# A mixture-of-experts decoder layer: a larger early table of expert jobs, rows gathered two jobs ahead, and new orders of work

**Trace summary.** The page is one execution under the profiler, slowest core; times in us unless marked ns, Lnnn a source line. Parts: engine busy times, 40 slices in busy tenths (PEclk is TensorE's granted clock), DMA queues, the critical chain, the costliest instruction groups (busy, mean ns, idle before and its releaser), DMA issues. The chain is left out here.

```text
span 250.1 us, 9539 instructions
## 1 busy us (share of the span) xinstructions
PE 220.4 (88%) x3357; PEld 184.2 (74%) x3360; DVE 187.4 (75%) x794; ACT 148.9 (60%) x349; POOL 128.1 (51%) x200
## 2 busy tenths in 40 slices
PE   8889999999999999999999998877998899899600
PEld 2677877887877877877877865556998799899500
DVE  2657677889889889888787986888795877667323
ACT  2365767877877877877877876525433355555300
POOL 1112213414536746847745455767477777656620
PEclk9999999999999999999999999985899999999955
DMA  7896999400000000000000000067766988776556
GB/s 221 242 346 265 413 409 405 185 3 4 3 25 14 11 26 16 11 24 19 24 11 16 12 13 26 24 202 229 211 193 201 268 277 239 237 253 205 181 174 171
DMA packets 24526, 36.31 MB, mean 145 GB/s; under 512 B 3726, under 2 KB 14225, under 8 KB 24224
## 3 DMA queue, kind: packets, MB, share of 16 engines
q1 hardware_dynamic: 20272, 29.98, 36.6%
q0 software_dynamic: 2272, 4.27, 4.9%
q10 hardware_dynamic: 1936, 1.46, 1.9%
HBM read 21.26 MB, written 14.89 MB: 145 GB/s over the span
## 5 line engine op out<-in xcount | busy, mean ns | idle before, releaser
L1918 POOL TENSOR_TENSOR rstd<-var,cst 128x1 f32<-128x1 f32 (+1 forms) x32 | 20.8, 650 | 69.0 <-DVE var L1316 49.4
L2019 POOL DMA_INDIRECT results<-y_sb,meta x39 | 38.8, 994 | 16.2 <-DVE xw_sb L1689 7.8
L506 PE MATMUL six<-gT_sb,gu_sb 128*128 128x128 f32 x312 | 44.2, 289 | 0.5 <-ACT gT_sb L983 0.4
L506 PEld LDWEIGHTS six<-gT_sb,gu_sb 128*128 128x128 f32 x312 | 40.1, 202 | 1.0 <-issue 0.6
L1977 POOL DMA_INDIRECT slots<-pay,slot_i x32 | 34.2, 1070 | 9.6 <-issue 5.6
L1103 ACT ACTIVATE jsilu<-six 128x256 f32<-128x256 f32 x39 | 15.0, 384 | 19.4 <-PE six L506 18.8
L506 PE MATMUL six<-downT_sb,hidT 128*128 x156 | 24.2, 282 | 1.6 <-DVE hidT L1672 1.5
L1672 DVE TENSOR_TENSOR hidT<-jsilu,six 128x256 f32<-128x256 f32 x39 | 16.2, 417 | 11.1 <-PE six L506 9.2
L1029 ACT ACTIVATE etanh<-six,xscale 128x1024 f32<-128x1024 f32 x16 | 17.8, 1114 | 8.5 <-PE six L506 8.5
L506 PEld LDWEIGHTS six<-downT_sb,hidT 128*128 128x128 f32 x156 | 20.7, 195 | 2.5 <-issue 2.3
L506 PEld LDWEIGHTS six<-wo_sb,oT_sb 128*128 128x128 f32 x128 | 15.5, 191 | 6.5 <-issue 6.5
(11 more groups left out here) (157 smaller groups left out, 526.6 us busy)
## 6 DMA issues: line engine op xcount, KB each, us to landing
gu_sb<-in_guT SPq DMA_DIRECT2D x39, 256.0 KB
slots<-empty_sb SPq DMA_DIRECT2D x16, 528.0 KB, 5.9
g_sb<-slots SPq DMA_DIRECT2D x39, 66.0 KB
ctxT_all<-in_ctxT SPq DMA_DIRECT2D x1, 1024.0 KB, 9.6
downT_sb<-in_downT SPq DMA_DIRECT2D x1, 1024.0 KB, 8.7
y_all<-results SPq DMA_DIRECT2D x4, 256.0 KB, 3.6
x_all<-in_x SPq DMA_DIRECT2D x2, 320.0 KB, 3.7
results<-y_sb,meta POOLq DMA_INDIRECT x39
```

Source lines behind the costliest of these rows:

```text
L506: return pe.matmul(o, lhsT=l, rhs=r, start=start, stop=stop, **kw)
L1918: nc.gpsimd.tensor_tensor(dst, src, half[:, 0:dst.shape[1]], ALU.pow).then_inc(semaphore, 1)
L2019: nc.gpsimd.indirect_dma_start(results, bass.IndirectOffsetOnAxis(meta[j % (2 * RING)][:, 0:1].bitcast(I32), 0), y_sb[k][:, :], None, boun ...
```

**Old kernel.**

| what | value |
|---|---|
| time, median of 3 (range) | 251.58 us (251.04 to 251.79) |
| the profiled execution: its own time, its span | 251.89 us, 250.1 us |
| PE busy, share of the span | 220.4 us (88%) |
| DVE busy, share | 187.4 us (75%) |
| ACT busy, share | 148.9 us (60%) |
| POOL busy, share | 128.1 us (51%) |
| early table copied (chain of waits, `early`, L1591) | 160.93 us |
| first gather of rows issued (chain of waits, SPq L466) | 162.27 us |
| last scatter of tiles 10 and 11 starts (timeline of GpSimd, L1977) | 168.05 us |
| first `gate_up` starts, last `down` starts (timeline of PE) | 166.35 us, 234.94 us |
| mean of a job's Silu, L1103, 39 of them | 384 ns |

**Computes.**

```python
x = x + attention(layernorm(x))                # 8 heads of 64, causal, RMS norm inside
x = x + cross_attention(layernorm(x), ctx)     # 16 heads of 8, tanh-clipped logits
xf = (layernorm(x) * gamma + beta).reshape(2048, 128)
probs = softmax(xf @ router_w.T)               # 8 experts
top_p, top_i = top_k(probs, 2)                 # each token goes to two experts
for e in range(8):
    xe = xf * gate_of(e)                       # zero where e was not chosen
    g, u = split(xe @ gate_up_w[e].T)          # 256 each
    out += (silu(g) * u) @ down_w[e].T
x = x + out
```

**Modification.** The early table counts tiles 0 to 11 (`total_b` of tiles 0 to 9 plus `both_b` of tiles 10 and 11) and holds 17 jobs; the first gather waits for 192 counts on both scatter semaphores, that is, for the pair of tiles 10 and 11 as well. `load_job` is split into `load_rows` and `load_weights`; rows have a ring of eight buffers and are issued two jobs ahead of the weights. Ten more warming matmuls (128x512, bf16) stand before the first job. The lists of all engines are laid anew. The lists of VectorE and the later part of TensorE's are left out here.

```diff
-EARLY = 13
-EARLY_TILES = 10
-EARLY_LANES = 16
+EARLY = 17
+EARLY_TILES = 12
+EARLY_LANES = 32
+LAID = 10
...
-            def load_job(j):
-
-                k = j % RING
+            def load_rows(j):
                 if j == 0:
                     sp.wait_ge(early_ready, 1)
                     sp.wait_ge(scattered[0], EARLY_SENT[0])
@@ -461,10 +461,15 @@
                 if (j if j < EARLY else j - EARLY) % LOOK == 0:
                     settle(sp)
                     look_up(j)
-                after(sp, rows_ready, j - RING)
+                k = j % ROW_RING
+                after(sp, rows_ready, j - ROW_RING)
+                sp.dma_start(g_sb[k][:, :], slots[bass.ds(starts[j], P), :]).then_inc(l_job[k], 16)
+            def load_weights(j):
+                k = j % RING
+                after(sp, gu_done, j - RING)
                 at_row = starts.pop(j)
-                sp.dma_start(g_sb[k][:, :], slots[bass.ds(at_row, P), :]).then_inc(l_job[k], 16)
-                after(sp, gu_done, j - RING)
                 x = (at_row >> CAP_BITS) - (at_row >> (CAP_BITS + E_BITS))
                 x = nc.s_assert_within(
                     x, 0, E - 1, skip_runtime_bounds_check_because="of the starts, those past the "
@@ -472,25 +477,53 @@
                 sp.dma_start(gu_sb[k][:, :], guT[:, bass.ds(x, 1), :].rearrange("p a f -> p (a f)")
                              ).then_inc(l_gu[k], 16)
 
...
+            load_rows(0)
+            load_weights(0)
+            load_rows(1)
+            load_rows(2)
+            load_rows(3)
+            load_weights(1)
+            load_rows(4)
+            load_weights(2)
...
             for i in range(FULL, JOBS - 1):
-                load_job(i + 1)
+                if i + 3 < JOBS:
+                    load_rows(i + 3)
+                load_weights(i + 1)
...
             def count_early():
 
-                after(pe, total_ready, EARLY_TILES - 1)
+                after(pe, total_ready, EARLY_TILES - 3)
                 after(pe, x2_ready, 12)
                 after(pe, logit_ready, 11)
+                after(pe, both_ready, EARLY_TILES - 1)
                 mm(early_count_ps, ones_b, total_b[:, 0], stop=False)
-                mm(early_count_ps, ones_b, total_b[:, 1], start=False)
+                mm(early_count_ps, ones_b, total_b[:, 1], start=False, stop=False)
+                mm(early_count_ps, ones_b, both_b[:, 0], start=False, stop=False)
+                mm(early_count_ps, ones_b, both_b[:, 1], start=False)
 
             def turn_early_table():
...
-            cross_project(14)
+            keep_warm(6, ko_bank)
             turn_early_table()
-            keep_warm(6, ko_bank)
             cross_attend(15)
             turn_xn(14)
             pe.wait_ge(early_ready, 1)
             rank(12)
+            keep_warm(1, idle_bank)
             turn_a(15)
             route(14)
+            keep_warm(2, idle_bank)
             cross_project(15)
+            keep_warm(3, idle_bank)
+            keep_warm(4, idle_bank)
             turn_g(0)
             gate_up(0)
+            turn_g(1)
             turn_xn(15)
-            turn_g(1)
+            turn_g(2)
             route(15)
             gate_up(1)
-            turn_g(2)
-            down(0)
             turn_g(3)
             gate_up(2)
+            turn_g(4)
+            down(0)
+            down(1)
+            gate_up(3)
+            down(2)
...
             cross_exp(15)
             turn_xn(14)
             turn_a(15)
-            carry(13)
+            router_exp(14)
             turn_g(0)
-            router_exp(14)
+            turn_g(1)
             turn_xn(15)
-            turn_g(1)
+            turn_g(2)
+            gate(0)
             router_exp(15)
-            gate(0)
-            turn_g(2)
             gate(1)
             turn_g(3)
+            turn_g(4)
             gate(2)
-            turn_g(4)
+            gate(3)
...
+            scatter(8, 2)
+            scatter(8, 1)
+            values(15)
             x2_power(12)
+            scatter(8, 3)
             line(12)
-            scatter(8, 2)
             x1_power(14)
-            values(15)
-            scatter(8, 1)
-            scatter(8, 3)
+            scatter(8, 0)
             x2_power(13)
+            fill_rows(10)
+            scatter(10, 0)
             x1_power(15)
-            fill_rows(10)
-            scatter(8, 0)
-            scatter(10, 0)
+            scatter(10, 3)
+            scatter(10, 1)
+            scatter(10, 2)
             x2_power(14)
             line(13)
+            line(14)
             fill_rows(12)
-            scatter(10, 3)
-            scatter(10, 1)
             x2_power(15)
-            scatter(10, 2)
+            line(15)
             scatter(12, 1)
             scatter(12, 3)
-            fill_rows(14)
-            line(14)
             scatter(12, 0)
             scatter(12, 2)
+            fill_rows(14)
+            send(0)
+            send(1)
             scatter(14, 0)
+            send(2)
             scatter(14, 2)
             scatter(14, 1)
             scatter(14, 3)
-            send(0)
-            send(1)
-            send(2)
             send(3)
             send(4)
-            line(15)
...
 RING = 6
+ROW_RING = 8
 LOOK = 3
-FULL = 15
-EARLY_SENT = (192, 128)
+FULL = 19
+BY_ACT = 13
+EARLY_SENT = (192, 192)
 
```

More of the change, by code:

```diff
@@ L299, in decoder_layer @@
         early_step, early_done, early_ready = sem("early_step"), sem("early_done"), sem("early_ready")
-        l_job = [sem(f"l_job{k}") for k in range(RING)]
+        l_job = [sem(f"l_job{k}") for k in range(ROW_RING)]
         l_gu = [sem(f"l_gu{k}") for k in range(RING)]
@@ L312, in decoder_layer @@
         gu_sb = [sb(f"gu_sb{k}", [P, 2 * F]) for k in range(RING)]
-        g_sb = [sb(f"g_sb{k}", [P, ROW]) for k in range(RING)]
+        g_sb = [sb(f"g_sb{k}", [P, ROW]) for k in range(ROW_RING)]
         gT_sb = [sb(f"gT_sb{k}", [P, P]) for k in range(3)]
@@ L324, in decoder_layer @@
         early_count_ps = few_bank[:, 288:288 + E]
-        early_table_ps = few_bank[0:1, 304:336]
+        early_table_ps = few_bank[0:1, 304:304 + 2 * EARLY_LANES]
         counts = sb("counts", [P, E])
@@ L473, in load_job @@
                              ).then_inc(l_gu[k], 16)
[L475 to L490, removed]
+            load_rows(0)
[6 more added lines that the diff above has]
+            load_weights(2)
+            load_rows(5)
+            load_weights(3)
+            load_rows(6)
+            load_weights(4)
+            load_rows(7)
+            load_weights(5)
+            load_rows(8)
+            load_weights(6)
+            load_rows(9)
+            load_weights(7)
+            load_rows(10)
+            load_weights(8)
+            load_rows(11)
+            load_weights(9)
+            load_rows(12)
+            load_weights(10)
+            load_rows(13)
+            load_weights(11)
+            load_rows(14)
+            load_weights(12)
+            load_rows(15)
+            load_weights(13)
+            load_rows(16)
+            load_weights(14)
+            load_weights(15)
+            load_weights(16)
+            load_rows(17)
+            load_weights(17)
+            load_rows(18)
+            load_rows(19)
+            load_weights(18)
+            load_rows(20)
+            load_rows(21)
+            load_weights(19)
             for i in range(FULL, JOBS - 1):
-                load_job(i + 1)
+                if i + 3 < JOBS:
+                    load_rows(i + 3)
+                load_weights(i + 1)
             load_results(sp, mybir.EngineType.SP, 0, (0, 1, 2, 3, 4))
@@ L745, in rank @@
                 ins.then_inc(rank_done, 2)
+            idle_bank = quad[:, 1]
             def keep_warm(n, dst):
@@ L884, in _ @@
             rank(10)
+            turn_xn(12)
             project_v(15)
-            turn_xn(12)
             cross_attend(13)
-            turn_p(15)
             pe.wait_ge(early_step, 1)
             route(12)
+            turn_p(15)
+            turn_xq(14)
             turn_a(13)
-            turn_xq(14)
             attend(15)
@@ L896, in _ @@
             project_o(15)
+            turn_xn(13)
             keep_warm(4, ko_bank)
-            turn_xn(13)
             cross_attend(14)
             route(13)
+            keep_warm(4, ko_bank)
             turn_xq(15)
-            keep_warm(4, ko_bank)
             turn_a(14)
+            cross_project(14)
             cross_scores(15)
-            cross_project(14)
+            keep_warm(6, ko_bank)
             turn_early_table()
-            keep_warm(6, ko_bank)
             cross_attend(15)
@@ L933, in _ @@
             gate_up(5)
+            count_rows()
             turn_g(7)
-            down(2)
             gate_up(6)
@@ L939, in _ @@
             gate_up(7)
+            turn_g(9)
+            down(4)
             gate_up(8)
-            down(4)
-            turn_g(9)
+            turn_g(10)
             down(5)
-            turn_table()
```

(258 more changed lines are left out.)

3 lines of the change are left out of this document (removed).

**Forecast.** From about 166 us TensorE's work was taken to set the end. Sum: 251.6 - 1.9 (idle times) - 2.0 (clock) + 1.5 (gather) + 0.3 (warming) + 0.4 (function changes) = 249.9 us, between 247.0 and 252.9 us.

**Outcome.** New time over old: 1.0114, so slower.

| | before | after |
|---|---|---|
| time, median | 251.69 us | 254.58 us |
| ratio to before, 95% interval | 1 | 1.0114 (1.0079 to 1.0149) |
| the profiled execution: its time, its span | 251.89 us, 250.1 us | 254.56 us, 252.7 us |
| first `gate_up` starts | 166.35 us | 170.52 us |
| last `down` ends | 235.65 us | 238.71 us |

The kernel is 2.9 us slower, and in the traces the last `down` ends 3.06 us later. The jobs start 4.17 us later and then take 1.11 us less, though a new hole lies among them. One of the four executions of the kernel after took 258.95 us and is left out of the ratio.

What follows compares the result with a forecast made beforehand.

Steps and rivals of the forecast that it cites:

- The function change: ScalarE does the first gate ahead of the last router exponential; changing function and back costs about 0.9 us twice, 0.4 on the path.
- The first gather 1.5 us later: The first gather, at 162.27 us, must now wait for the scatters of tiles 10 and 11; estimated 1.5 us later.
- The warming matmuls, 0.3 us: The ten warming matmuls lie mostly in the wait for the first gather, so they cost only 0.3 us.
- Half of the slow clock back: TensorE, 165 to 180 us: warming matmuls and a denser job list save half the slow clock's loss, 2 us.
- The two idle times: TensorE idling 1.46 us from 190 to 195 us and 0.78 from 215 to 220; 1.9 of 2.2 us should go.
- The strongest way to end slower: Scatters 3 us late, TensorE idle through both function changes, clock at half: 1.9 us back against 3 + 1.8, 254.4 us.

**Why the prediction was wrong.**

The main cause is on ScalarE. The new list ran the first job's gate (Silu) ahead of the last router exponential, so that ScalarE loaded function tables three times instead of once, 1.28 us each, and TensorE stood still 3.29 us behind them. Putting that one pair of calls back, with all the rest of the change in place, took the ratio to before from 1.0114 (1.0079 to 1.0149) to 0.998 (0.9935 to 1.0025); making the same exchange alone in the kernel before gave 1.0116 (1.0037 to 1.0196). With three calls of other engines put ahead, putting the pair back took the ratio from 1.0062 (1.0033 to 1.0091) to 0.993 (0.9892 to 0.9967).

- **The function change, forecast at 0.9 us twice with 0.4 us on the path.** The mechanism was named and mis-sized, and this is the step that failed. The row read as a Silu of 1.28 us was a table load of 1.28 us with the Silu of 0.38 us after it, so two more changes are 2.56 us of ScalarE's time. And almost all of it lay on the path: it was said that other jobs' work fills in, but each job's rows are turned through one bank that ScalarE itself empties, and that copy stood behind the loads in ScalarE's list. Measured with the pair put back: 2.4 us less from the first job to the last in the traces, 3.4 us by the ratios.
- **The first gather 1.5 us later.** It went out 3.05 us later (165.32 us instead of 162.27), but 1.21 us of that stood in the trace already at 133 us, ahead of every changed call. The rest, 1.84 us, is near the forecast. The wait forecast, for the scatters of tiles 10 and 11, is only part of the reason: by the same count the table itself came 1.62 us later, and the scatters held the gather 0.2 us beyond it. Both end at nearly the same time: where the table came 0.9 us sooner, in two kernels with three calls put ahead, the gather still went out at most 0.1 us sooner, and SyncE's wait ended with a scatter.
- **The warming matmuls, 0.3 us, lying in the wait.** Fair in the changed kernel: TensorE's first turn of rows waited for VectorE anyhow, and without them the first `gate_up` began at 170.81 us, with them at 170.52. The rest of the late start, 1.1 us, was not forecast: the first job's rows were weighed 3.62 us after their gather, not 2.42, since VectorE's new list puts tile 15's residual ahead of them. With the weighing and two other calls put ahead and the pair on ScalarE put back, it came 1.91 us after the gather, and then the warming did hold the job up: its rows were ready at 168.28 us (167.93 + 0.35) and were turned at 169.78, behind seven warming matmuls.
- **Half of the slow clock back, 2 us.** By the same count, slow-clock work lost fell from 4.1 us to 1.5 us (1.86 x 0.08 + 5.00 x 0.27), more than forecast. It bought nothing that the times show: without the warming matmuls the clock was 0.50 for 10 us and the ratio 1.0098 (1.0058 to 1.0138), because the longer matmuls ran in the time that TensorE otherwise spent waiting for ScalarE. The sum counted the clock and the wait as two terms that add; they overlap.
- **The two idle times, 1.9 of 2.2 us.** Half right. The wait of 1.46 us for the final table went away, and the same 5 us are now full, but from 200 to 210 us, where the kernel before was full, 0.72 us are idle (4.83 and 4.45 us busy of 5). The 0.78 us from 215 to 220 us did not: rows came in time and TensorE waited 1.23 us for a weight load instead, which took 5.64 us from issue to landing (212.48 to 218.12 us).
- **The strongest way to end slower, 254.4 us.** It supposed a gather 3 us late, both function changes on the path, a clock that stays at half, and 1.9 us of idle time won back; its terms add up to 254.5 us. The measured 254.58 us is nearly that, in part by luck. The function changes were on the path as it said. The clock did not stay at half, the idle time came back only in part, and 1.21 us of the gather's 3.05 came from ahead of the changed stretch.

In sum: without the extra loads the jobs take 65.76 us instead of 69.30, 3.5 us less, and start 4.5 us later (1.6 us of that stood in the trace already ahead of the changed calls), and the kernel ties with the one before. The loads are what made it slower. When the three calls were put ahead too, the ratio was 0.993 (0.9892 to 0.9967). Of this further 0.5%, if it is real, the traces show 0.44 us at the first job's start (170.46 us against 170.90); the intervals overlap.

**What to carry to other kernels.**

When calls on ScalarE change places, write down the function of each call in order and count the changes, each at the length of a table load in the trace, and then look at what stands behind them in the same list. The Trainium skill ("ScalarE: Activation LUTs", section "Table sets: the hidden batching unit") has the rule to do all calls of one set of functions before the next; here breaking it for a single call of 0.30 us cost two loads of 1.28 us and made the whole change slower. A larger early batch also waits for more input: price its start by whatever ends last of its table, the transfers that it needs and the calls that the lists put ahead of its first ones. And before two traces are compared by the clock, look at a call ahead of the change: here it was 1.21 us apart.

**What the runs showed of the hardware that was not expected.**

- A change of function on ScalarE cost little more than the load: one Silu ended at 174.52 us (174.14 + 0.38), the load took 174.54 to 175.82, and the exponential began at 175.83. Without a change the next call began 0.10 us before the one ahead had ended (177.82 against 177.54 + 0.38). The Trainium skill ("ScalarE: Activation LUTs", section "What ACT_TABLE_LOAD costs") has about 1283 ns for the load, which this trace bears out at 1.28 us, and about 1380 ns of drain beside it, 2.66 us in all for a change; here it was 1.31 us from the end of the one function to the start of the other, and the measurement decides.
- A slow TensorE clock can be free. In the changed kernel without the ten warming matmuls the clock was 0.50 from 170 to 180 us, and the kernel took as long, within the intervals, as with 1.00 and 0.92 (1.0098 and 1.0114), because TensorE waited for ScalarE in that stretch (1.39 us there, 3.29 us with the warming).
- Two executions can be apart well ahead of a change. TensorE stood still for 1.11 us at 41 us in the trace of the changed kernel, in calls that the change leaves alone, and not in the trace of the kernel before; one of the six traces with the changed lists doesn't have the gap.
